# Column of the sums by TensorE and scalings moved into its constants, behind the Gram of a group-norm and attention kernel

## The chip, the cores and the metric

The kernel runs on all 8 cores of one Trainium2 chip, each core with one of the 8 images (128 x 128 pixels, 256 channels, f32). The metric is the device time of the slowest core in microseconds (us). Each timed kernel is run several times and the median counts; the kernel before has a median of 215.62 us.

## The reference

Two layers on x of shape (8, 128, 128, 256), each with a group norm (32 groups of 8 channels) in front:

```python
# layer 0: channel attention
xn = gn(x)                                  # (g - mean) / sqrt(var + eps), over H, W and the 8 channels
s = einsum('bcn,bnd->bcd', p, q)            # Gram of the normalized image, 256 x 256
m = softmax(s, axis=-1)
x = x + gamma * (q @ m) + xn
# layer 1: covariance pooling on a 48 x 48 crop of gn(x)
cov = centred Gram of the crop;  A = cov / trace
... five Newton-Schulz steps (ITER_N = 5) on 256 x 256 matrices, mean over a row, times sqrt(trace)
y = sigmoid(conv(relu(conv(y, w1) + b1), w2) + b2)      # on a 1 x 1 image: the middle taps only
x = x + y * gn(x)
```

The kernel never forms the normalized image. With N = 16384 pixels it computes the Gram G of the raw x and the channel sums s, and gets the mean m and r0 = 1/sqrt(var + eps) per group from s and the diagonal of G. The centred Gram is G - m_row * (s - N m)_col - s_row * m_col; the softmax's scores are its entries times r0 of the row and of the column.

## The kernel before, in words

**Stages.** While the image is loaded (32 groups of four image columns), ScalarE casts each group to f16 (`half_of`), VectorE forms the f16 remainder, and TensorE multiplies heads with heads and remainders into the banks G0 and G1 (L935, L936). The channel sums are formed partly by VectorE (`accd`, partly folded) and partly by TensorE in bank ROW, which ScalarE copies to `accp`. Then comes the stretch of the change: statistics, scores, softmax, the 256 x 256 weights Wm (L643), and from them the second group norm's statistics (L656 to L674) without another pass over the image. The crop's products follow (L972), their Gram (L999, L1000), the Newton-Schulz products (L872), the gate's two matrix-vector products (L880), and last the image times the final weights with the stores.

**Order of the work.** Every engine has its own list of instructions, written out by hand, and runs it in that order. Semaphores (`e["..."]`) tie them. `link` on VectorE makes the engine wait for its own last instruction. A table `CHAIN` (L72) fits filling steps into the stages; at `fill("asm")` etc. each engine issues its part of them. The letters are kinds of steps: R turns a pair of image columns of the last four groups by TensorE (8 transposes of f16, L840) and ScalarE copies the result to `xs` (L395); T does so in f32 with a remainder by VectorE; E is a product for a finished pair; S stages a pair for a transposing DMA. Stage "asm" has six R steps in the banks TP0, TP1, G0, G1, TP0, TP1, stage "rank" two R and two T.

**Behind the Gram, engine by engine.**
- TensorE (L940 to L956): three products for the sums in ROW (`onesf` or `share` times `accd`, `accp`), four transposes of pieces of G (L895 to L900), the diagonal's column sums into COL (L949), then `fill("asm")`, r0's row from a diagonal matrix (`row_from_diagonal`, L906), `fill("rank")`, `fill("max")`, seven matmuls that keep it busy (L912), the last T step, and then Wm's product with Sc.
- VectorE (L585 to L655): pieces of G, `dgm` (the masked diagonal blocks), Sc (`whole`, L555), the group sums of ROW (L592), the column `scol` of the sums (`row_to_column`, L535: the row times the identity, summed, twice), the group sums of the diagonal (L597), a scaling of both by 1/(GN N) (L598), mean squared, variance, its column (`column`: L529, L531), a row of negative means (L604), the columns mcol, nmcol, shcol, the identity times r0 (L611), two rank-one updates of Sc (L614, L617), the scores with their maxima (L624), nmx (L627).
- GpSimd: r0 as a power of the variance's column (L351), and the constants at the head (L333 to L348).
- ScalarE (L414 to L428): the copies of ROW and G0, the six copies of `fill("asm")`, then the exponential (L425), then the copies of "rank".

The order on ScalarE and on TensorE around the change:

```python
421  fill("asm")                     # ScalarE
423  act.wait_ge(e["expo"], 1)
425  nc.scalar.activation(V[:, k, :], scores[:, k, :], ACT.Exp, ...
950  last.then_inc(e["diag"], 1)     # TensorE
951  fill("asm")
952  row_from_diagonal("dgr0", MAT[:, 0:C], "r0row")
```

Of the kernel before, what the change touches and what calls it, by code (L numbers as in the profile page):

```python
# [12 lines left out]
N = H * W_  # L13
# [124 lines left out]
def build(nc, x, gamma, w1, b1, w2, b2, out):  # L138
# [5 lines left out]
    with ctx:  # L144
# [27 lines left out]
        ident16 = sb("ident16", [P, P], f16)  # L172
        ident2 = sb("ident2", [P, 2, P])
        ones16, share = sb("ones16", [P, QUADRANT], f16), sb("share", [P, P])
        i15 = sb("i15", [P, KB, C])
        mask = sb("mask", [P, KB, NG])
        nhalf, half = sb("nhalf", [P, KB]), sb("half", [P, 1])
# [4 lines left out]
        gst, gst1 = sb("gst", [P, 2, NG]), sb("gst1", [P, 2, NG])  # L182
        sqm, ve = sb("sqm", [P, NG]), sb("ve", [P, NG])
        dgr = sb("dgr", [P, KB, P])
        nm_row, s_row, ns_row = sb("nm_row", [P, C]), over(C), over(C)
        bz_row, beta, unused = sb("bz_row", [P, C]), over(C), sb("unused", [P, C])
        alpha = over(C)
        c0 = sb("c0", [P, NG])
        picks = sb("picks", [P, 2, KB, NG])
        mcol, nmcol, shcol, r0col = (sb(n, [P, KB]) for n in ("mcol", "nmcol", "shcol", "r0col"))  # L190
        scol, mwcol, qcol, alphacol = (sb(n, [P, KB]) for n in ("scol", "mwcol", "qcol", "alphacol"))
        mx, nmx, den = sb("mx", [P, KB]), sb("nmx", [P, KB]), sb("den", [P, KB])
        rden, acol = sb("rden", [P, KB]), sb("acol", [P, KB])
# [18 lines left out]
        def bank(name):  # L212
# [30 lines left out]
        scaled_pool, shifted_pool = sem("scaled_pool"), sem("shifted_pool")  # L243
        scaled_dve, shifted_dve = sem("scaled_dve"), sem("shifted_dve")
        e = {n: sem("e_" + n) for n in (
            "gsum_done gsum_read fold_d psum_read sums gram e0 e1 u0 u1 dgm diag ve r0 dgr0 r0row S Sc stat expo den W wsph wsp SW shw shw_read mw Q "
            "qrow ve1 r1 nb1 srow_ps cov c0e c1e cu0 cu1 td tr_ps itr trm sq covS cent A T0 y h1ps hb z zb ez dga alpha alpha_in q wfh "
            "wf beta").split()}
        block = ctx.enter_context(nc.Block())
# [80 lines left out]
        @block.gpsimd  # L330
        def _(pool):
            g = nc.gpsimd
            g.memset(ident[:, :], 0.0)  # L333
            g.memset(ones16[:, :], 1.0)
            g.memset(share[:, :], 1.0 / QUADRANT)
            g.memset(onesf[:, :], 1.0)
            g.memset(mask[:, :, :], 1.0)
            g.memset(nhalf[:, :], -0.5)
            g.memset(half[:, :], 0.5).then_inc(pool_const, 1)
            pool.wait_ge(pool_const, 1)  # L340
            g.affine_select(out=ident[:, :], in_=ident[:, :], compare_op=ALU.not_equal, fill=1.0, base=0,
                            pattern=[[-1, P]], channel_multiplier=1).then_inc(pool_const, 1)

            g.affine_select(out=mask[:, :, :], in_=mask[:, :, :], compare_op=ALU.is_ge, fill=0.0, base=0,
                            pattern=[[P, KB], [-GN, NG]], channel_multiplier=1).then_inc(pool_const, 1)
            pool.wait_ge(pool_const, 3)
            g.affine_select(out=mask[:, :, :], in_=mask[:, :, :], compare_op=ALU.is_ge, fill=0.0, base=GN - 1,
                            pattern=[[-P, KB], [GN, NG]], channel_multiplier=-1).then_inc(pool_const, 1)  # L348

            pool.wait_ge(e["ve"], 1)  # L350
            g.tensor_tensor(r0col[:, :], vecol[:, :], nhalf[:, :], ALU.pow).then_inc(e["r0"], 1)  # L351

            pool.wait_ge(e["wsph"], 1)
            g.tensor_tensor(wsp[:, :, 1, :], Wm[:, :, :], wsp[:, :, 0, :], ALU.subtract).then_inc(e["wsp"], 1)
            pool.wait_ge(e["ve1"], 1)
            g.tensor_tensor(r1col[:, :], vecol[:, :], nhalf[:, :], ALU.pow).then_inc(e["r1"], 1)

            pool.wait_ge(e["trm"], 1)
            g.tensor_tensor(sq[:, 0:1], trm[:, 0:1], half[:, :], ALU.pow).then_inc(e["sq"], 1)

            for i, P_next in enumerate((scores_v, V_v)):
                pool.wait_ge(mat_act, 3 * i + 1)
                pool.wait_ge(mat_dve, 3 * i + 1)
                g.tensor_copy(P_next[:, :, C:C + 1], Q_v[:, :, C:C + 1]).then_inc(column_moved, 1)

            pool.wait_ge(e["q"], KB)
            pool.wait_ge(e["alpha_in"], 1)
            for i, q in enumerate(EARLY_PAIRS[:POOL_EARLY]):
                pool.wait_ge(early_done, i + 1)
                dst = xs[:, 2 * q:2 * q + 2, :]  # L370
                g.tensor_tensor(dst, dst, both_rows(alpha), ALU.mult).then_inc(scaled_pool, 1)  # L371
                if i == 0:
                    pool.wait_ge(e["beta"], 1)
                pool.wait_ge(scaled_pool, i + 1)
                g.tensor_tensor(dst, dst, both_rows(beta), ALU.add).then_inc(shifted_pool, 1)  # L375
# [123 lines left out]
        def _(dve):  # L499
# [89 lines left out]
            dve.wait_ge(e["S"], 1)  # L589
            link(whole())  # L590
            dve.wait_ge(e["sums"], 1)
            v.reduce_sum(gst[:, 0, :], groups(ROW[:, 0:C]), AX.X)  # L592
            for last in row_to_column(scol, ROW[:, 0:C]):
                link(last)

            dve.wait_ge(e["diag"], 1)
            link(v.reduce_sum(gst[:, 1, :], groups(COL[:, C:2 * C]), AX.X))  # L597
            link(ts(gst[:, :, :], gst[:, :, :], 1.0 / (GN * N), None, ALU.mult))  # L598
            mean = gst[:, 0, :]
            link(tt(sqm[:, :], mean, mean, ALU.mult))  # L600
            link(stt(out=ve[:, :], in0=gst[:, 1, :], scalar=EPS, in1=sqm[:, :], op0=ALU.add, op1=ALU.subtract))
            column(vecol[:, :], ve[:, :]).then_inc(e["ve"], 1)

            ts(groups(nm_row[:, :]), spread(mean), -1.0, None, ALU.mult)  # L604
            link(column(mcol[:, :], mean))
            ts(nmcol[:, :], mcol[:, :], -1.0, None, ALU.mult)
            link(stt(out=shcol[:, :], in0=mcol[:, :], scalar=-float(N), in1=scol[:, :], op0=ALU.mult, op1=ALU.add))

            dve.wait_ge(e["r0"], 1)
            for k in range(KB):  # L610
                last = ts(dgr[:, k, :], ident[:, :], r0col[:, k:k + 1], None, ALU.mult)  # L611
            last.then_inc(e["dgr0"], 1)
            for k in range(KB):
                last = stt(out=Sc[:, k, :], in0=nm_row[:, :], scalar=shcol[:, k:k + 1], in1=Sc[:, k, :], op0=ALU.mult, op1=ALU.add)  # L614
            link(last)
            for k in range(KB):
                last = stt(out=Sc[:, k, :], in0=ROW[:, 0:C], scalar=nmcol[:, k:k + 1], in1=Sc[:, k, :], op0=ALU.mult,  # L617
# [40 lines left out]
            fill("max2")  # L658
            dve.wait_ge(e["qrow"], 1)
            link(v.reduce_sum(gst1[:, 1, :], groups(MAT[:, 0:C]), AX.X))  # L660
            link(ts(gst1[:, :, :], gst1[:, :, :], 1.0 / (GN * N), None, ALU.mult))
            ymean = gst1[:, 0, :]
            link(tt(sqm[:, :], ymean, ymean, ALU.mult))
            link(stt(out=ve[:, :], in0=gst1[:, 1, :], scalar=EPS, in1=sqm[:, :], op0=ALU.add, op1=ALU.subtract))
# [151 lines left out]
        def _(pe):  # L816
# [122 lines left out]

            pe.wait_ge(e["fold_d"], 1)  # L940
            pe.wait_ge(e["psum_read"], 1)
            mm(ROW[:, 0:C], onesf[:, :], accd[:, 0:C], start=True, stop=False)
            mm(ROW[:, 0:C], share[:, :], accp[:, 0:C], start=False, stop=False)
            mm(ROW[:, 0:C], share[:, :], accp[:, C:2 * C], start=False, stop=True).then_inc(e["sums"], 1)
            transposed_pieces(("e0", "e1", "u0")).then_inc(e["S"], 1)
            pe.wait_ge(e["dgm"], 2)
            for k in range(KB):
                for a in range(2):
                    last = mm(COL[:, C + k * P:C + (k + 1) * P], onesf[:, :], dgm[:, k, a, :], start=(a == 0), stop=(a == 1))  # L949
            last.then_inc(e["diag"], 1)  # L950
            fill("asm")
            row_from_diagonal("dgr0", MAT[:, 0:C], "r0row")
            fill("rank")
# [22 lines left out]
            pe.wait_ge(e["wsp"], 1)  # L976
            pe.wait_ge(e["Q"], 1)

            row_of(MAT[:, 0:C], lambda k: onesf[:, :], lambda k: Q[:, k, :]).then_inc(e["qrow"], 1)
            pe.wait_ge(e["shw_read"], 1)  # L980
            row_of(ROW[:, 0:C], lambda k: stat[:, 0, k, :], lambda k: Wm[:, k, :]).then_inc(e["mw"], 1)
            fill("sw")
# [123 lines left out]
```

## Time and profile before

| | |
|---|---|
| timed runs | 215.62 us median of 3 (215.38 to 216.01) |
| profiled execution | 214.74 us, span of its slowest core 212.9 us |
| spans of the 8 cores | 211.6 to 212.9 us |
| granted TensorE clock | 0.999 to 1.000 of full speed on every core |
| busy on the slowest core | TensorE 200.2 us (94%), VectorE 164.3 (77%), ScalarE 97.5 (46%), GpSimd 38.5 (18%) |

The span runs from the first to the last instruction of a core; the execution's own time is 1.8 us longer. Times within the trace count from the span's start. Busy time of TensorE is that of pipelined matmuls whose ends are modelled. In the rows PE is TensorE's matmuls, PEld its weight loads, DVE VectorE, ACT ScalarE, POOL GpSimd; L12 is a line of the kernel, which can be that of a helper.

### The profile page before, as it was taken

What the parts mean: (1) busy time and instruction counts of PE and PEld (TensorE: products, weight loads), DVE (VectorE), ACT (ScalarE), POOL (GpSimd) and SP (SyncE); (2) the same over time, 40 slices, a digit from 0 to 9 for tenths busy, and PEclk for the clock granted to TensorE, in tenths of its full rate; (3) what the DMA queues carried; (4) which work ended last, traced back from release to release, by engine and by line L of the source; (5) the groups of instructions that cost most, each with busy time, mean ns of one, the idle gap of its engine ahead of it and who ended that gap; (6) DMA issues with size and microseconds to landing.
All of it is one profiled execution on the core that took longest, in us unless ns stands there. A gap on an engine that the chain in (4) does not pass through costs nothing.

```text
span 212.9 us, 3787 instructions; the slowest of 8 cores (211.6 to 212.9 us)
## 1 busy us (share of the span) xinstructions
PE 200.2 (94%) x1513; PEld 143.6 (67%) x1513; DVE 164.3 (77%) x296; ACT 97.5 (46%) x148; POOL 38.5 (18%) x46
## 2 busy tenths in 40 slices
PE   2999789999999899999999999998999999999993
PEld 2743334444445767556856888897888888888882
DVE  4389799999983988699768496657389999985552
ACT  2455656756702693798872697776340000000000
POOL 3000000000000102100000101000029999990000
PEclk9999999999999999999999999999999999999999
DMA  6999999999999933008429379999975899999995
GB/s 130 259 287 346 331 337 336 328 346 304 261 193 209 212 80 97 0 0 102 87 55 182 74 138 213 184 213 211 179 149 215 324 373 340 326 347 339 349 333 224
DMA packets 63538, 47.97 MB, mean 225 GB/s; under 512 B 55712, under 2 KB 56224, under 8 KB 62112
## 3 DMA queue, kind: packets, MB, share of 16 engines
q1 hardware_dynamic: 61360, 41.17, 76.6%
q10 hardware_dynamic: 2160, 6.55, 9.0%
q8 instruction: 12, 0.20, 0.4%
q14 instruction: 6, 0.05, 0.1%
HBM read 17.30 MB, written 16.78 MB: 160 GB/s over the span
## 4 chain that ended last, share of the span: by engine, by line
PE 50%; DMA 7%; DVE 6%; ACT 2%; issue 1%; DVEq 0%
PE TP L851 13%; PE G L851 9%; DMA xs<-kept 7%; PE ROW L851 6%; PE X L851 4%; PE G L972 4%; PE X L972 2%; PE G L999 2%; PE MAT L851 2%; PE G L872 2%; PE G L1000 1%; PE X L872 1%; PE COL L880 1%; PE ROW L886 1%; DVE kept L518 1%; ACT V L425 1%
## 5 line engine op out<-in xcount | busy, mean ns | idle before, releaser
L935 PE MATMUL G<-parts 128*128 128x512 f16 x96 | 36.9, 385 | 1.7 <-DVE parts L574 1.7
L574 DVE TENSOR_TENSOR parts<-xs,parts 128x1024 f16<-128x1024 f32 x24 | 28.7, 1219 | 7.2 <-ACT parts L379 7.0
L379 ACT ACTIVATE parts<-xs 128x1024 f16<-128x1024 f32 x24 | 25.0, 1055 | 20.0 <-DMA xs<-in_x 18.0
L379 ACT ACTIVATE kept<-xs 128x512 f16<-128x512 f32 (+1 forms) x44 | 28.6, 699 | 7.0 <-DMA xs<-kept 3.9
L936 PE MATMUL G<-parts 128*128 128x384 f16 x96 | 31.5, 328 | 0.0
L518 DVE TENSOR_TENSOR kept<-xs,kept 128x512 f16<-128x512 f32 x36 | 23.1, 686 | 9.3 <-ACT kept L379 9.0
L371 POOL TENSOR_TENSOR xs<-xs,kept 128x512 f32<-128x512 f32 x13 | 16.5, 1271 | 27.5 <-DVE kept L794 27.5
L935 PEld LDWEIGHTS G<-parts 128*128 128x128 f16 x96 | 9.4, 98 | 16.5 <-issue 4.0
L851 PE MATMUL TP<-wsp,xs 128*128 128x256 f16 x168 | 20.3, 272 | 0.0
L851 PE MATMUL G<-wf,xs 128*128 128x256 f16 x168 | 19.5, 273 | 0.0
L379 ACT ACTIVATE xs<-TP 128x512 f32<-128x512 f32 (+2 forms) x20 | 13.3, 681 | 11.4 <-PE TP L851 8.4
L851 PEld LDWEIGHTS TP<-wsp,xs 128*128 128x128 f16 x168 | 16.4, 99 | 2.8
L851 PEld LDWEIGHTS G<-wf,xs 128*128 128x128 f16 x168 | 16.4, 98 | 1.9
L375 POOL TENSOR_TENSOR xs<-xs,kept 128x512 f32<-128x512 f32 x13 | 16.5, 1271 | 1.3 <-DVE kept L796 0.4
L851 PE MATMUL TP<-wf,xs 128*128 128x256 f16 x144 | 16.7, 273 | 0.0
L851 PEld LDWEIGHTS TP<-wf,xs 128*128 128x128 f16 x144 | 14.1, 98 | 1.6
L579 DVE TENSOR_TENSOR accd<-accd,xs 128x1024 f32<-128x1024 f32 x12 | 14.6, 1216 | 0.0
L351 POOL TENSOR_TENSOR r0col<-vecol,nhalf 128x2 f32<-128x2 f32 x1 | 0.7, 712 | 70.2 <-DVE vecol L531 70.2
L936 PEld LDWEIGHTS G<-parts 128*128 128x128 f16 x96 | 9.5, 99 | 5.5 <-issue 0.2
L812 DVE TENSOR_TENSOR xs<-G,kept 128x512 f32<-128x512 f32 x14 | 9.6, 689 | 3.8 <-PE G L851 3.7
L687 DVE TENSOR_TENSOR parts<-kept,parts 128x432 f16<-128x432 f32 (+1 forms) x12 | 10.1, 847 | 2.9 <-ACT parts L379 2.7
L935 PE MATMUL G<-kept 128*128 128x512 f16 x32 | 12.1, 380 | 0.0
(247 smaller groups left out, 337.6 us busy)
## 6 DMA issues: line engine op xcount, KB each, us to landing
xs<-in_x SPq DMA_DIRECT2D x11, 1024.0 KB, 28.6
out<-xs SPq DMA_DIRECT2D x18, 512.0 KB, 6.7
xs<-in_x SPq DMA_DIRECT2D x10, 512.0 KB, 11.9
out<-xs ACTq DMA_DIRECT2D x10, 512.0 KB, 8.0
out<-xs ACTq DMA_DIRECT2D x5, 256.0 KB, 3.9
out<-xs SPq DMA_DIRECT2D x3, 256.0 KB, 2.6
kept<-in_L_conv_w SPq DMA_DIRECT2D x2, 256.0 KB, 2.9
xs<-kept SPq DMA_TRANSPOSE x26, 5.1
```

The costliest lines, as they stand in the source:

```text
L371: g.tensor_tensor(dst, dst, both_rows(alpha), ALU.mult).then_inc(scaled_pool, 1)
L375: g.tensor_tensor(dst, dst, both_rows(beta), ALU.add).then_inc(shifted_pool, 1)
L379: copy = lambda o, i: nc.scalar.activation(o, i, ACT.Copy)
L518: tt(staged(i)[:, :, C:2 * C], xs[:, t0:t0 + 2, :], staged(i)[:, :, 0:C], ALU.subtract).then_inc(sl_done, 1)
L574: tt(half_of(gr)[:, :, C:2 * C], x_g, half_of(gr)[:, :, 0:C], ALU.subtract).then_inc(l_done, 1)
L579: tt(acc, acc, x_g, ALU.add).then_inc(accd_done, 1)
L687: tt(ghl[:, m, :, 1, c_0:c_0 + cn], g, ghl[:, m, :, 0, c_0:c_0 + cn], ALU.subtract).then_inc(gl_done, 1)
L812: tt(xs[:, 2 * q:2 * q + 2, :], obanks[i % OBANKS][:, :].rearrange("p (t c) -> p t c", t=2), both_rows(beta), ALU.add).then_inc(late_done, 1)
L851: last = mm(ps[:, t * C:(t + 1) * C], part(k, a)[:, 2 * q + t, :], w[:, k, b, :], start=(j == 0), stop=(j + 1 == len(terms)))
L935: mm(G0[:, :], h[:, 0:P], h, **io)
L936: last = mm(G1[:, 0:3 * P], h[:, P:C], h[:, P:2 * C], **io)
L972: last = mm(ps, wsp[:, k, w, m * P:(m + 1) * P], src, start=(j == 0), stop=(j + 1 == len(terms)))
```

## The change

- The constants `group_inv` (1/(GN N)) and `share_inv` (1/(GN N 32)) are set at the head by GpSimd. They take the place of `onesf` and `share` in the products of the sums, of the diagonal and of the second statistic's row, so the scalings of both statistics on VectorE (L598, L661) are gone.
- The column of the sums is no longer taken from the row by VectorE (L593): TensorE computes it into two columns of X0, six products of f32 with one moved column, behind the diagonal's sums and ahead of `fill("asm")`. It waits for VectorE's reduction of ROW ("whole"), which stands behind VectorE's reads of X0.
- The row of negative means is gone (L604): the first rank-one update reads the group means as a broadcast, and the sign and the scale stand in a new column `nshcol`. The identity times r0 stays on VectorE.

```diff
+        group_inv, share_inv = sb("group_inv", [P, P]), sb("share_inv", [P, P])
...
+            g.memset(group_inv[:, :], 1.0 / (GN * N))
+            g.memset(share_inv[:, :], 1.0 / (GN * N * QUADRANT))
...
-            v.reduce_sum(gst[:, 0, :], groups(ROW[:, 0:C]), AX.X)
-            for last in row_to_column(scol, ROW[:, 0:C]):
-                link(last)
+            v.reduce_sum(gst[:, 0, :], groups(ROW[:, 0:C]), AX.X).then_inc(e["whole"], 1)
 
             dve.wait_ge(e["diag"], 1)
             link(v.reduce_sum(gst[:, 1, :], groups(COL[:, C:2 * C]), AX.X))
-            link(ts(gst[:, :, :], gst[:, :, :], 1.0 / (GN * N), None, ALU.mult))
...
-            ts(groups(nm_row[:, :]), spread(mean), -1.0, None, ALU.mult)
             link(column(mcol[:, :], mean))
-            ts(nmcol[:, :], mcol[:, :], -1.0, None, ALU.mult)
-            link(stt(out=shcol[:, :], in0=mcol[:, :], scalar=-float(N), in1=scol[:, :], op0=ALU.mult, op1=ALU.add))
-
+            ts(nmcol[:, :], mcol[:, :], -float(GN * N), None, ALU.mult)
+            dve.wait_ge(e["scol"], 1)
+
+            link(stt(out=shcol[:, :], in0=mcol[:, :], scalar=-1.0 / GN, in1=X0[:, C:C + KB], op0=ALU.mult, op1=ALU.add))
+            ts(nshcol[:, :], shcol[:, :], -float(GN * N), None, ALU.mult)
             dve.wait_ge(e["r0"], 1)
             for k in range(KB):
                 last = ts(dgr[:, k, :], ident[:, :], r0col[:, k:k + 1], None, ALU.mult)
             last.then_inc(e["dgr0"], 1)
-            for k in range(KB):
-                last = stt(out=Sc[:, k, :], in0=nm_row[:, :], scalar=shcol[:, k:k + 1], in1=Sc[:, k, :], op0=ALU.mult, op1=ALU.add)
+            dve.wait_ge(e["dgr0"], 1)
+            for k in range(KB):
+                last = stt(out=groups(Sc[:, k, :]), in0=spread(mean), scalar=nshcol[:, k:k + 1], in1=groups(Sc[:, k, :]),
+                           op0=ALU.mult, op1=ALU.add)
...
-            link(ts(gst1[:, :, :], gst1[:, :, :], 1.0 / (GN * N), None, ALU.mult))
...
-            mm(ROW[:, 0:C], onesf[:, :], accd[:, 0:C], start=True, stop=False)
-            mm(ROW[:, 0:C], share[:, :], accp[:, 0:C], start=False, stop=False)
-            mm(ROW[:, 0:C], share[:, :], accp[:, C:2 * C], start=False, stop=True).then_inc(e["sums"], 1)
+            mm(ROW[:, 0:C], group_inv[:, :], accd[:, 0:C], start=True, stop=False)
+            mm(ROW[:, 0:C], share_inv[:, :], accp[:, 0:C], start=False, stop=False)
+            mm(ROW[:, 0:C], share_inv[:, :], accp[:, C:2 * C], start=False, stop=True).then_inc(e["sums"], 1)
...
-                    last = mm(COL[:, C + k * P:C + (k + 1) * P], onesf[:, :], dgm[:, k, a, :], start=(a == 0), stop=(a == 1))
+                    last = mm(COL[:, C + k * P:C + (k + 1) * P], group_inv[:, :], dgm[:, k, a, :], start=(a == 0), stop=(a == 1))
             last.then_inc(e["diag"], 1)
+            pe.wait_ge(e["whole"], 1)
+            for m in range(KB):
+                terms = [(accd, 0, group_inv), (accp, 0, share_inv), (accp, C, share_inv)]
+                for j, (acc, c_0, weight) in enumerate(terms):
+                    last = mm(X0[:, C + m:C + m + 1], acc[:, c_0 + m * P:c_0 + (m + 1) * P], weight[:, 0:1], start=(j == 0),
+                              stop=(j + 1 == len(terms)))
+            last.then_inc(e["scol"], 1)
             fill("asm")
...
-            row_of(MAT[:, 0:C], lambda k: onesf[:, :], lambda k: Q[:, k, :]).then_inc(e["qrow"], 1)
+            row_of(MAT[:, 0:C], lambda k: group_inv[:, :], lambda k: Q[:, k, :]).then_inc(e["qrow"], 1)
```

## Rows read from the trace of the kernel before

**Rows 1.** Chain of waits, 66 to 80 us: start, us, what.
```profile
71.00 0.44 DVE gst L597
...
73.53 0.48 DVE dgr L611 x2
...
75.86 0.42 DVE scores L624
...
76.66 0.17 DVE nmx L627
...
76.86 1.28 ACT V L425 x4
...
79.10 0.66 PE COL L831 x4
```

**Rows 2.** Timeline of ScalarE, 70.5 to 77: start, us, instruction [idle before <-releaser].
```profile
71.15 1.02 ACT L379 ACTIVATE xs<-TP 128x1024 f16<-128x1024 f16 x1 [3.06 <-PE TP L840]
72.07 1.02 ACT L379 ACTIVATE xs<-TP 128x1024 f16<-128x1024 f16 x1
...
74.78 1.98 ACT L379 ACTIVATE xs<-TP 128x1024 f16<-128x1024 f16 x2
76.86 0.60 ACT L425 ACTIVATE V<-scores,nmx,r0col 128x256 f32<-128x256 f32 x1
```

**Rows 3.** Timeline of all engines, 69 to 72.
```profile
69.43 0.97 PEld L949 LDWEIGHTS COL<-dgm,onesf 128*128 128x128 f32 x8 [0.47 <-DVE dgm L587]
...
70.07 0.42 DVE L592 TENSOR_REDUCE gst<-ROW 128x32 f32<-128x256 f32 x1
70.31 0.99 PEld L840 LDWEIGHTS TP<-ident,parts 128*128 128x128 f16 x16
...
70.83 0.08 DVE L535 DVE_READ_ACCUMULATOR2_ANT scol<- 128x1 f32 x1
...
71.46 0.20 DVE L598 TENSOR_SCALAR gst<-gst 128x64 f32<-128x64 f32 x1
```

**Rows 4.** Timeline of TensorE's weight loads at the gate's second product, 152 to 153.
```profile
152.00 0.97 PEld L880 LDWEIGHTS COL<-hid,kept 128*128 128x128 f32 x8
...
152.81 0.54 PEld L851 LDWEIGHTS MAT<-wsp,xs 128*128 128x128 f16 x5
```

**Rows 5.** Instructions of L880: durations in ns (least/median/most), first and last start.
```profile
L880 PE MATMUL COL<-hid,kept x8: 169/250/250, 152.1 to 152.8; 128*128 128x1 f32 x8
```

**Rows 6.** Timeline of all engines, 72 to 75.
```profile
72.23 0.45 PEld L840 LDWEIGHTS TP<-ident,parts 128*128 128x128 f16 x8
...
72.70 0.71 POOL L351 TENSOR_TENSOR r0col<-vecol,nhalf 128x2 f32<-128x2 f32 x1 [70.15 <-DVE vecol L531]
...
73.14 0.45 PEld L840 LDWEIGHTS TP<-ident,parts 128*128 128x128 f16 x8 [0.47 <-ACT xs L379]
...
74.07 0.71 PE L906 MATMUL MAT<-dgr,onesf 128*128 128x128 f32 x4 [0.30 <-DVE dgr L611]
```

**Rows 7.** Timeline of all engines at the second statistic, 86 to 88.
```profile
86.91 0.16 DVE L672 TENSOR_TENSOR nb<-r1col,bzcol 128x2 f32<-128x2 f32 x1
...
87.22 0.71 ACT L441 ACTIVATE kept<-X,nb,r1col 128x432 f32<-128x432 f32 x1 [0.74 <-PE X L972]
```

**Rows 8.** Busy time by stretch: stretch, us, each engine's busy us (instructions), clock, DMA share, GB/s.
```profile
79.10:112.00 32.90, 32.82 (x213) 21.24 (x214) 26.37 (x55) 24.92 (x41) 1.86 (x2) 1.00 0.32 57
```

**Rows 9.** Chain of waits, 128 to 146.
```profile
128.58 0.39 ACT Q L379
...
129.83 15.71 DMA xs<-kept x3
```

**Rows 10.** Timeline of all engines at the head, 1 to 4.
```profile
1.15 0.20 POOL L336 MEMSET onesf<- 128x128 f32 x1
...
2.31 0.24 POOL L347 TENSOR_SCALAR_AFFINE_SELECT mask<-mask 128x64 f32<-128x64 f32 x1
2.60 0.48 DVE L560 MEMSET dgW<- 128x512 f32 x1
```

More of the change, by code:

```diff
@@ L184, in build @@
         dgr = sb("dgr", [P, KB, P])
-        nm_row, s_row, ns_row = sb("nm_row", [P, C]), over(C), over(C)
+        s_row, ns_row = over(C), over(C)
         bz_row, beta, unused = sb("bz_row", [P, C]), over(C), sb("unused", [P, C])
@@ L189, in build @@
         picks = sb("picks", [P, 2, KB, NG])
-        mcol, nmcol, shcol, r0col = (sb(n, [P, KB]) for n in ("mcol", "nmcol", "shcol", "r0col"))
+        mcol, nmcol, shcol, nshcol, r0col = (sb(n, [P, KB]) for n in ("mcol", "nmcol", "shcol", "nshcol", "r0col"))
         scol, mwcol, qcol, alphacol = (sb(n, [P, KB]) for n in ("scol", "mwcol", "qcol", "alphacol"))
@@ L245, in build @@
         e = {n: sem("e_" + n) for n in (
-            "gsum_done gsum_read fold_d psum_read sums gram e0 e1 u0 u1 dgm diag ve r0 dgr0 r0row S Sc stat expo den W wsph wsp SW shw shw_read mw Q "
+            "whole scol gsum_done gsum_read fold_d psum_read sums gram e0 e1 u0 u1 dgm diag ve r0 dgr0 r0row S Sc stat expo den W wsph wsp SW shw shw_read mw Q "
             "qrow ve1 r1 nb1 srow_ps cov c0e c1e cu0 cu1 td tr_ps itr trm sq covS cent A T0 y h1ps hb z zb ez dga alpha alpha_in q wfh "
```

## The prediction

> **What bounds the kernel now.** I read the page first (TensorE busy 94% of the span, its clock at full speed throughout), then the chain of waits around the edited lines, then the timeline of each engine there, because the chain names one releaser at a time. From the end of the Gram to the softmax the chain runs on VectorE alone: the group sums of the diagonal start at 71.00, the scaling of the identity by r0 at 73.53, the scores at 75.86, the negated maxima at 76.66, and ScalarE's exponential starts at 76.86 [rows 1]. Read alone, that says that each VectorE instruction taken out there is time won.
>
> ScalarE's own timeline says something else. Ahead of the exponential it has six copies of 128x1024 f16 in its program order (stage "asm", the transposed pieces of the last four groups). It idles 3.06 us until TensorE has made the first piece, starts at 71.15, starts the next at 72.07, and is never idle until the sixth ends at 74.78 + 1.98 = 76.76 [rows 2]. Starts are 0.92 apart (72.07 - 71.15); the sixth starts near 75.72, so the exponential could have started near 75.72 + 0.92 = 76.64 at the earliest. It started at 76.86. VectorE is the later of two chains, by 0.22 us only. And the second chain begins at TensorE: its first transposes follow straight behind the diagonal's sums, with a weight load at 70.31 [rows 3], and the first copy follows 0.84 us behind that load.
>
> **What is taken off VectorE.** The two masked reductions that turn the sums into a column go; the last part starts at 70.83 and the diagonal's reduction follows at 71.00 [rows 3]. Without them it waits for TensorE's diagonal sums. Their eight weight loads span 69.43 to 70.40 and the last matmul is done near 70.6, so the reduction starts near 70.63: 0.37 won. The scaling at L598 goes too: it starts at 71.46 and the next instruction 0.23 later (0.195 of work and a link), so 0.23 won. The variance's column is then ready 0.60 earlier, GpSimd's power starts at 72.10 instead of 72.70 [rows 6], and the identity's scaling at 72.93 instead of 73.53. The row of negative means leaves (0.20 of VectorE's time), the scaled shcol column comes in (0.17 plus a link), so the short operations before the scaling also keep pace. The wait for the new column is covered: it is asked for near 72.5 and, as below, done near 72.0. The rank-one update reads a broadcast instead of a row: same element count; bounded by the sister line with a broadcast at 0.42 against 0.48 for the row form, and at worst one more link, 0.1; I take 0.05 for the link ahead of it. Sc is ready near 75.2 instead of 75.7.
>
> **What is put on TensorE.** Behind the diagonal's sums and ahead of the "asm" transposes stand now a wait for VectorE's reduction of the sums ("whole") and six f32 products of one moved column. An f32 product is two load/matmul pairs in the trace: the diagonal's four products have eight loads [rows 3]. So twelve pairs.
> - The wait: that reduction runs 70.07 to 70.49 [rows 3]; with 0.06 for the semaphore the first load is at 70.55, where TensorE now loads at 70.31: 0.24.
> - The products: the head's matrix-vector product is the same form, 128x1 f32. Eight of its loads begin at 152.00 and the next line's load stands at 152.81 [rows 4], 0.101 a pair; twelve cost 1.22. Bounds: nothing, if the loads hid wholly beside other work, and 12 x 0.250 = 3.0 if the median duration of one were its pace [rows 5]. I take 0.101, as it is this very form in a row.
>
> So the first transpose's load moves from 70.31 to 71.77, by 1.46. Everything queued behind on TensorE moves with it: the pieces, r0's row, then the pieces and transposes of stage "rank". Who waits for them decides.
>
> **ScalarE.** Its first copy moves to 72.61 and it then works without a pause, as before. The fifth piece needs the bank of the first copy and the sixth that of the second; TensorE loads for them at 72.23 and 73.14 [rows 6], far ahead of the copies that read them (74.78 and 75.72), and both sides move alike. The exponential can start at 76.64 + 1.46 = 78.10, against 76.86 now: **+1.24**.
>
> **VectorE's gain.** r0's row stands behind the sixth piece on TensorE: its loads move from 74.07 to about 75.05 (sixth piece from 73.14 to 74.60, plus 0.45 of loads), its end to 75.05 + 0.71 = 75.8 [rows 6]. The scores need it, so they start at about 75.9, as now (75.86), though Sc is 0.5 earlier: the whole gain is lost to this row, and the negated maxima are ready near 76.8. They are no longer what the exponential waits for.
>
> **Behind it.** From the exponential the chain goes by ScalarE to a copy that frees a bank for TensorE's last transpose (79.10) [rows 1], and from there TensorE is busy 32.82 of 32.90 us up to 112.00 [rows 8], so a shift at 79.10 stays. Near 129 the chain leaves it: ScalarE waits for TensorE until 128.58, and three transposing DMAs in a row take it from 129.83 to 145.54 [rows 9]. The ring of staged pairs starts from work that TensorE released, so it moves with it. After it come the gate's scalars and products back to back. I expect nothing to be given back.
>
> **The second statistic.** The scaling L661 goes, the same form as L598: 0.23. What it feeds is nb1, which runs 86.91 to 87.07; ScalarE's first use at 87.22 had waited for TensorE's crop product [rows 7]. Hidden by that product: 0 won; if that cover were gone, -0.23.
>
> **At the head.** GpSimd gets two more memsets of 128x128 ahead of its constants. One shows 0.20, so at most 0.4 and, as they overlap, about 0.2. Its last constant is done at 2.31 + 0.24 = 2.55; VectorE, which uses it next, is held by its own memset from 2.60 to 3.08 [rows 10]. Covered, both ways of counting (2.95 at worst). Without that cover TensorE's warm-up would start by as much later, and the real work behind it waits for the loads. The constants' values cost TensorE nothing: same shapes.
>
> **Sum.** +0.24 (wait) + 1.22 (twelve pairs) - 0.22 (what ScalarE had in hand) = +1.24. The profiled execution took 214.74 us, with a span of 212.9; it would become 215.98. It is 0.88 under the median of the timed runs, so on the median: 215.62 + 1.24 = **216.9**, a ratio of 1.0058.
>
> The Trainium skill, "TensorE: Matmul & The Clock Gate", section "Back-to-back issue gap", gives matmuls of 1 to 64 moved columns a floor of about 25 ns. An estimate from this floor is 12 x 0.025 = 0.30 for the products, and the sum would be +0.32 or 215.9. The row of the matrix-vector product is four times that; the section "LDWEIGHTS" under the same title of the Trainium skill (columns over 1.2, about 107 ns for 128) fits this row [rows 4].
>
> **Rivals.**
> - **The loads hide.** The new products slip beside the diagonal's matmuls or the wait and cost next to nothing. For: loads are pulled ahead of running matmuls in [rows 3] (70.31 while the diagonal's last one still runs). Against: the same form, in a row with other work ready behind it, is paced by its loads [rows 4]. Then only the wait is left: 76.64 + 0.24 = 76.88, +0.02, or 215.6. Chance 0.06. (The Trainium skill's floor, from "Back-to-back issue gap", is a case of it, at most 215.9.)
> - **Taken up later.** The staged ring, or another wait that a DMA ends, gives part of the shift back. For: 15.7 us of the chain are DMA [rows 9]. Against: each starts from work released by TensorE. If half is given back: 215.62 + 0.6 = 216.2, within the margin. Chance 0.09.
> - **The chain as it reads: faster.** ScalarE's copies are not a bound, the pieces being ready early enough, and what VectorE loses counts in full, at r0's scaling and again at nb1. Place: the start of the exponential; it decides if that start follows the negated maxima, and r0's row isn't held by the transposes. -0.60 - 0.23 = -0.83, or 214.8. For: the chain names VectorE on every step [rows 1]. Against: ScalarE ended 0.10 before the exponential, with no pause [rows 2]. Chance 0.05.
> - **Products at their duration**, not pipelined: 3.0 + 0.24 - 0.22 = +3.0, or 218.6. Against: [rows 4]. Chance 0.03.
>
> **Numbers.** Forecast 0.77, its own range 216.4 to 217.3 (0.1 each for semaphores, pace of the pairs and the pick of ScalarE's earliest start, and the scatter of the timed runs, 215.38 to 216.01). A difference of 0.3%, 0.65 us, is about what can be told from none. Slower 0.77 + 0.03 = 0.80; same 0.06 + 0.09 = 0.15; faster 0.05. The range of 8 in 10 reaches toward the second rival on the low side: 216.1 to 217.5.
>
> **What would show it.** After the change: twelve records for X0 with one column right behind the diagonal's sums, about 0.10 apart, the first near 70.55; ScalarE's first copy of a piece near 72.6, with its idle time before it near 4.5 instead of 3.06; the exponential near 78.1, directly behind the last copy, and the negated maxima a good microsecond earlier; the scores still waiting for r0's row. The forecast is wrong if the exponential starts before 77.5, or if it starts at 78.1 and the span doesn't grow by more than a microsecond.

## The result, and the profile after

The changed kernel took 217.76 us (median of 5 runs, 217.27 to 218.12), the kernel before 215.38 in the same measurement: ratio 1.0108, 95% interval 1.0067 to 1.015. It is slower, as forecast, but by 2.4 us and not by 1.24. The profiled execution took 218.0 us with a span of 215.9 on its slowest core, core 0. In this document a median is that of all runs, while a ratio leaves out the slow ones (over 1.5% above the fastest of their kernel, or with one die longer at a lower clock), so the two can differ a little.

The stretch that the change touches came out as forecast. First the chain of waits of the changed kernel (start, us, what). Where [rows 1] had VectorE from 71.00 to 76.86, TensorE's products and ScalarE's six copies now stand. From the sixth copy this chain goes straight to TensorE's next transposes at 80.06; the exponential, which stands behind the same copy on ScalarE, starts beside them:

```profile
71.20 1.16 PE COL L951 x8
72.36 1.46 PE X L957 x12
73.82 0.48 PE TP L842 x8
...
74.41 5.61 ACT xs L382 x6
80.02 0.04 issue
80.06 0.66 PE TP L833 x4
```

The timeline of the same core shows the pieces of it:

```profile
71.20 0.97 PEld L951 LDWEIGHTS COL<-dgm,group_inv 128*128 128x128 f32 x8 [0.47 <-DVE dgm L590]
71.84 0.42 DVE L595 TENSOR_REDUCE gst<-ROW 128x32 f32<-128x256 f32 x1
72.32 0.30 PEld L957 LDWEIGHTS X<-group_inv,accd 128*128 128x128 f32 x2
...
73.57 0.99 PEld L842 LDWEIGHTS TP<-ident,parts 128*128 128x128 f16 x16
...
74.41 1.94 ACT L382 ACTIVATE xs<-TP 128x1024 f16<-128x1024 f16 x2 [4.54 <-PE TP L842]
74.61 0.48 DVE L612 TENSOR_SCALAR dgr<-ident,r0col 128x128 f32<-128x128 f32 x2
77.56 0.42 DVE L627 CUSTOM_DVE_ANT_0 scores<-Sc,MAT 128x256 f32<-128x256 f32 x1 [0.63 <-PE MAT L908]
78.36 0.16 DVE L630 SCALAR_TENSOR_TENSOR nmx<-mx,r0col 128x2 f32<-128x2 f32 x1
...
79.84 0.64 ACT L428 ACTIVATE V<-scores,nmx,r0col 128x256 f32<-128x256 f32 x1
```

Counted from the diagonal's first weight load (69.43 in [rows 3], 71.20 here), the first piece's load moved from 0.88 to 2.37, ScalarE's first copy from 1.72 to 3.21, and the exponential from 7.43 to 8.64: **+1.21**. ScalarE's idle time ahead of the copies grew from 3.06 [rows 2] to 4.54. The negated maxima are done 1.3 us ahead of the exponential, and the scores wait for r0's row.

But core 0 was late before any of this: the diagonal's load itself stood 1.77 us later than on core 6 in [rows 3]. Busy time by stretch in the load stage, core 0, changed kernel (columns as in [rows 8]):

```profile
24.00:27.00 3.00, 0.94 (x5) 0.50 (x6) 2.23 (x2) 2.69 (x4) 0.00 (x0) 0.96 1.00 341
27.00:30.00 3.00, 3.00 (x10) 1.15 (x9) 3.00 (x4) 2.06 (x3) 0.00 (x0) 0.50 1.00 355
```

and the timeline there:

```profile
23.48 0.33 PE L938 MATMUL G<-parts 128*128 128x384 f16 x1
23.69 2.00 ACT L382 ACTIVATE parts<-xs 128x1024 f16<-128x1024 f32 x2 [4.04 <-DMA xs<-in_x]
24.77 1.23 DVE L577 TENSOR_TENSOR parts<-xs,parts 128x1024 f16<-128x1024 f32 x1 [2.70 <-ACT parts L382]
26.06 0.39 PE L937 MATMUL G<-parts 128*128 128x512 f16 x1 [2.25 <-DVE parts L577]
```

TensorE waited 2.25 us for group 8, the first one that lies in a load of 1 MB; 0.7 us behind its end the granted clock falls to 0.50 (1.2 GHz), for 3.4 us. In core 0 of the kernel before the same wait was 0.75 us, and none of its eight cores lost the clock in this stage:

```profile
25.16 0.39 PE L935 MATMUL G<-parts 128*128 128x512 f16 x1 [0.75 <-DVE parts L574]
```

The stage lies 40 us ahead of the changed lines. So the question for the experiments was not where the 1.2 us are, but whether the other microsecond belongs to the change.

### The profile page after: what moved, and what is told of

It reads as the page before. It is cut to its first block, busy times and chain, and to the rows that moved or that the text cites. A ratio compares the mean times of both kernels' runs of the same rounds, so it can differ in the third digit from the quotient of the medians.

```text
span 215.9 us, 3805 instructions; the slowest of 8 cores (213.1 to 215.9 us)
## 1 busy us (share of the span) xinstructions
PE 203.0 (94%) x1525; PEld 145.3 (67%) x1525; DVE 163.7 (76%) x290; ACT 97.2 (45%) x148; POOL 38.8 (18%) x48
## 4 chain that ended last, share of the span: by engine, by line
PE 72%; DMA 16%; DVE 4%; ACT 4%; SPq 2%; issue 1%; DVEq 0%; ACTq 0%
PE TP L853 13%; PE G L937 10%; PE G L853 9%; DMA xs<-in_x 8%; PE G L938 8%; DMA xs<-kept 7%; PE ROW L853 5%; PE X L853 4%; PE G L981 4%; ACT xs L382 3%; PE X L981 2%; SPq L300 2%; PE ROW L929 2%; PE G L1008 2%; PE MAT L853 2%; PE G L874 2%
## 5 line engine op out<-in xcount | busy, mean ns | idle before, releaser
L937 PE MATMUL G<-parts 128*128 128x512 f16 x96 | 37.8, 394 | 2.8 <-DVE parts L577 2.8
L938 PE MATMUL G<-parts 128*128 128x384 f16 x96 | 32.2, 336 | 0.0
```

Of the source, the lines that this page charges most:

```text
L937: mm(G0[:, :], h[:, 0:P], h, **io)
L938: last = mm(G1[:, 0:3 * P], h[:, P:C], h[:, P:2 * C], **io)
```

## The experiments

In the tables "stretch" is the time from the diagonal's first weight load to the exponential, the same on all cores of a profile within 0.01 us. A spell of 3.4 us at half clock (the expectations call it a half-clock window) takes a core's mean granted clock to 0.992, so I count in all runs the cores with a mean under 0.9955 ("half-clock cores"); single runs above 230 us are left out of these counts. The count doesn't tell where in a run the spell lay; that shows only in the profiles.

### Is the rest the change's? Four kernels beside the kernel before

**after_again**: the changed kernel, unedited.

> The changed kernel once more. In its first profile the stretch from the diagonal's first weight load to the exponential grew by 1.21 us on every core, but the diagonal itself came 0.5 us later in the median of the cores, and two cores had 3.4 us at half clock near 26 us, where TensorE waits for loads. Theory A (the change costs 1.2 to 1.3 us, the rest is where the loads leave the clock in the runs that were drawn): the stretch is 8.65 again, such half-clock windows are found in runs of the kernel before too, and the ratio over all runs is nearer 1.006 than 1.011. Theory B (the change itself, by its two memsets or its layout, makes TensorE lose the clock during the loads): such windows only in the changed kernel, ratio 1.011 again.

**scalings_only**:

```diff
-            v.reduce_sum(gst[:, 0, :], groups(ROW[:, 0:C]), AX.X).then_inc(e["whole"], 1)
+            v.reduce_sum(gst[:, 0, :], groups(ROW[:, 0:C]), AX.X)
+            for last in row_to_column(scol, ROW[:, 0:C]):
+                link(last)
...
-            pe.wait_ge(e["whole"], 1)
-            for m in range(KB):
...
```

> The changed kernel with the sums' column taken by VectorE as before: scalings stay in the constants, no row of negative means, no products of one column on TensorE. Theory A: diagonal's load to exponential 7.44 - 0.22 = 7.22, now held by ScalarE's copies and no longer by VectorE; time 0.999 of the kernel before. If the chain of waits were the whole truth (VectorE alone), 7.44 - 0.43 = 7.0. Theory B: the memsets and the layout are still in, so time 1.004 or more and half-clock windows during the loads.

**column_only**: the six products and the wait ahead of them put into the kernel before, with `onesf` and `share` for weights:

```diff
+            pe.wait_ge(e["whole"], 1)
+            for m in range(KB):
+                terms = [(accd, 0, onesf), (accp, 0, share), (accp, C, share)]
...
```

> The kernel before with the column alone moved to TensorE (six products of one column and the wait ahead of them, in the old constants); scalings and the row of negative means stay on VectorE, no new memsets. Theory A: diagonal's load to exponential 8.65, as in the changed kernel, since ScalarE's copies hold it; time 1.006. Theory B: the same stretch, but no half-clock windows during the loads beyond those of the kernel before, time 1.006 where the changed kernel has 1.011.

**head_only**:

```diff
+            g.memset(group_inv[:, :], 1.0 / (GN * N))
+            g.memset(share_inv[:, :], 1.0 / (GN * N * QUADRANT))
```

> The kernel before with nothing but the two new constants set at the head by GpSimd (unused). Theory A: stretch 7.44, time 1.000. Theory B: time 1.004 to 1.005, with half-clock windows near 25 us on some core in most runs.

| kernel | median us | ratio to before (95%) | stretch | half-clock cores |
|---|---|---|---|---|
| before | 215.57 | | 7.44 | 20 of 264 |
| after_again | 218.03 | 1.0088 (1.0046 to 1.013) | 8.65 | 10 of 96 |
| scalings_only | 214.94 | 0.9977 (0.9937 to 1.0016) | 7.25 | 11 of 96 |
| column_only | 216.45 | 1.0073 (1.0034 to 1.0111) | 8.65 | 11 of 96 |
| head_only | 215.79 | 0.9999 (0.9959 to 1.0039) | 7.44 | 6 of 96 |

The whole of the longer stretch is the column on TensorE: 8.65 with the column alone, 7.25 without it. Theory B falls: the memsets alone do nothing to the time that shows (0.9999), and half-clock cores are found in the kernel before too, 7.6% against 10.4% in the changed one. The three kernels of this table with the new constants have 27 of 288 (9.4%), the two without 31 of 360 (8.6%). But the repeat did not bring the changed kernel down to the 1.006 of theory A: its ratio is 1.0088, and the medians differ by 2.46 us again. In runs without a half-clock core the kernel before has a median of 215.17 (21 runs) and the changed one 216.55 (6 runs): +1.38; the means of the same runs differ by 1.74. In the first measurement four of the changed kernel's five runs had one or two half-clock cores, and in all four the slowest core was one of them.

scalings_only also shows that VectorE's share was small. I had expected 7.22 by ScalarE's copies or 7.0 by the chain of waits. On its slowest core, at 69.17 for the diagonal's load, the two come together:

```profile
74.52 1.98 ACT L382 ACTIVATE xs<-TP 128x1024 f16<-128x1024 f16 x2
...
76.22 0.16 DVE L630 SCALAR_TENSOR_TENSOR nmx<-mx,r0col 128x2 f32<-128x2 f32 x1
76.42 0.60 ACT L428 ACTIVATE V<-scores,nmx,r0col 128x256 f32<-128x256 f32 x1
```

The exponential follows the maxima by 0.04, so this run didn't tell the two apart; one below does.

### Taking the lottery out of the load stage, and moving the products

**before_loads**, **after_loads**, **scalings_loads**: groups 8 and 9 in two loads of 512 KB, in the kernel before, in the changed one, and in scalings_only:

```diff
-ALONE = (0, 1, 2, 3, 4, 5, 6, 7, GROUPS - 2, GROUPS - 1)
+ALONE = (0, 1, 2, 3, 4, 5, 6, 7, 8, 9, GROUPS - 2, GROUPS - 1)
```

> The kernel before, with groups 8 and 9 of the image loaded by two DMAs of 512 KB instead of one of 1 MB. In every profile so far TensorE waits for group 8, the first one in a load of 1 MB, by 0.5 to 2.4 us near 24 us, and the half-clock windows of 3.4 us follow the longest of these waits. Theory A (what the first measurement showed above 1.25 us was drawn there, not made by the change): the wait near 24 us shrinks by about 1.5 us or is gone, no half-clock windows near 25 us, the diagonal comes 0.5 to 1 us earlier and the time is 0.995 to 0.998. Rival: the loads are a bound of the whole stage, the wait only moves to a later group; windows and time as before.

> The changed kernel with the same two smaller loads. Theory A: without the lottery of the load stage the changed kernel stands 1.25 to 1.5 us over the kernel before with the same loads (ratio of the two 1.006 to 1.007); diagonal's load to exponential 8.65. Theory B (the change costs 2.3 us): 2.3 us over it, ratio 1.011.

> The changed kernel with the column taken by VectorE again (scalings in the constants, no row of negative means) and the two smaller loads. Theory A: 0.2 under the kernel before with the same loads, stretch 7.25, ratio to the kernel before 0.993 to 0.997: a version under both kernels. Rival: only the 0.2 of the stretch, 0.999, if the loads give nothing.

**products_in_gap**: the changed kernel with stage "asm" cut in two:

```diff
-CHAIN = [("asm", "RRRRRR", GRAM_BANKS), ...
+CHAIN = [("asm", "RRRR", GRAM_BANKS), ("asm2", "RR", GRAM_BANKS), ...
...
+            fill("asm")
             pe.wait_ge(e["whole"], 1)
             for m in range(KB):
...
             last.then_inc(e["scol"], 1)
-            fill("asm")
+            fill("asm2")
```

> The changed kernel with the six products moved behind the fourth piece of stage asm, where TensorE waits for ScalarE anyway, and on VectorE the identity's scaling ahead of the wait for the column. Theory A (the cost is that ScalarE's copies start late): first copy 1.72 us after the diagonal's first load as in the kernel before, no pause in the copies, exponential 7.45 after the diagonal's load (now held by Sc, which waits for the column), time 1.000. Rival (TensorE's extra 1.2 us cost wherever they stand, since it is the busiest engine): stretch near 8.6, time 1.006.

| kernel | median us | ratio to before (95%) | stretch | half-clock cores |
|---|---|---|---|---|
| before | 217.06 | | | 45 of 264 |
| before_loads | 214.95 | 0.9925 (0.9892 to 0.9958) | 7.43 | 2 of 96 |
| after_loads | 216.64 | 0.9995 (0.9961 to 1.0029) | 8.65 | 1 of 96 |
| scalings_loads | 215.20 | 0.9944 (0.9905 to 0.9983) | 7.25 | 2 of 88 |
| products_in_gap | 217.80 | 1.0048 (1.0005 to 1.009) | 7.62 | 20 of 88 |

With the smaller loads there are far fewer half-clock cores, and the kernel before gains 0.75%. Not all of the gain is the clock: its cores without such a spell have a median span of 213.0 in this measurement, those of before_loads 212.3. The two spells that the profiles of before_loads and scalings_loads show lie near 150 us and not in the load stage. Waits do not vanish either: on core 0 the matmul of the next group waits 0.58, and the diagonal's load comes 0.2 us earlier in the mean of the cores (68.54 against 68.76 in the profile of the kernel before), not the 0.5 to 1 that I expected. But group 8 is early: on core 0 of before_loads its weight load stands at 23.30 after a wait of 0.31, where that of the kernel before had waited 1.19 and that of the changed kernel 2.69 us:

```profile
23.30 0.10 PEld L935 LDWEIGHTS G<-parts 128*128 128x128 f16 x1 [0.31 <-DVE parts L574]
```

The pair after_loads and before_loads prices the change: 1.69 us between the medians. scalings_loads is under the kernel before, but by its loads: its median is 0.25 over before_loads, and not 0.2 under it as expected, although its stretch is 7.25.

products_in_gap is the test of why the products cost what they do. They are the same twelve pairs, behind the fourth piece instead of ahead of the first. Two waits had to move with them: VectorE scales the identity ahead of its wait for the column, and TensorE's seven matmuls that keep it busy wait until VectorE has read it. Its slowest core, diagonal's load at 71.66:

```profile
73.39 1.94 ACT L382 ACTIVATE xs<-TP 128x1024 f16<-128x1024 f16 x2 [3.06 <-PE TP L843]
74.39 0.30 PEld L959 LDWEIGHTS X<-group_inv,accd 128*128 128x128 f32 x2
...
78.28 0.42 DVE L628 CUSTOM_DVE_ANT_0 scores<-Sc,MAT 128x256 f32<-128x256 f32 x1 [0.15 <-DVE Sc L621]
...
79.28 0.60 ACT L429 ACTIVATE V<-scores,nmx,r0col 128x256 f32<-128x256 f32 x1 [0.29 <-DVE nmx L631]
```

ScalarE waits 3.06 us for the first piece again, as in [rows 2], and the stretch falls from 8.65 to 7.62: 1.03 of the 1.21 us came from the place of the products, ahead of ScalarE's first copy. The 0.17 over my 7.45 are the column, for which Sc waits. The rival (the same cost wherever they stand) falls, and not for this stretch alone: from the exponential to the crop's first product this kernel has 8.71, as the kernel before, where the changed kernel has 8.76. So up to the crop the change costs 0.18 with the products here and 1.26 with them there. Its time can't be held against the others: it had 20 half-clock cores of 88, and in its profile TensorE waited up to 3.10 us for group 8.

### Slope, wait, and who holds the exponential at 7.25

**twice_loads**: after_loads with the six products issued twice. **wait_loads**: scalings_loads with `pe.wait_ge(e["whole"], 1)` ahead of `fill("asm")`. **five_loads**: scalings_loads with one copy less ahead of the exponential:

```diff
-CHAIN = [("asm", "RRRRRR", GRAM_BANKS), ("rank", "RRTT", MAX_BANKS), ...
+CHAIN = [("asm", "RRRRR", GRAM_BANKS), ("rank", "RRRTT", MAX_BANKS), ...
```

**small_loads**: the kernel before with the first 16 groups in loads of 512 KB.

> The changed kernel with the smaller loads and the six products issued twice over (24 load/matmul pairs, the second six overwrite the first). Theory A (each pair on TensorE ahead of the pieces costs its pace, in full, to the end): stretch from the diagonal's load to the exponential 8.65 + 1.21 = 9.86, time 1.2 to 1.5 us over the changed kernel with the same loads. Theory C (what the changed kernel loses beyond its 1.26 us of stretch, some 0.4 us, is a constant of a later stage and not of the shift): exactly 1.2. Theory D (the staged ring adds a fifth of any shift): 1.5, and the stretch from the trace's product to the gate near 37.2.

> Column by VectorE, scalings in the constants, smaller loads, and on TensorE the wait for VectorE's reduction of the sums ahead of stage asm, without any products. Theory A: the first piece's load moves by 0.24 and ScalarE's copies with it, stretch 7.25 + 0.24 = 7.49, time +0.2 on the same kernel without the wait (215.2), which is within the margin. Rival (a wait that short is hidden in TensorE's queue): stretch 7.25.

> Column by VectorE, scalings in the constants, smaller loads, and one of the six pieces moved from stage asm to stage rank, so that ScalarE has five copies ahead of the exponential. Theory A (ScalarE's copies hold the exponential at 7.25): now VectorE holds it, stretch 7.0 (7.43 less the 0.43 of VectorE's two removed instructions). The copy is made behind the exponential instead, so the crop's start gains at most 0.2 or nothing. Rival (VectorE's chain holds it already): stretch 7.25.

> The kernel before with the first 16 groups loaded by DMAs of 512 KB each. Theory A: no wait for group 8 and no half-clock window, as with groups 8 and 9 alone, time 0.990 to 0.995. Rival: more DMAs of half the size load slower on the whole, and waits come later: 0.995 to 1.0.

In this measurement most cores of every kernel had a mean granted clock of 0.87. The medians were 235.29 us for the kernel before, 239.12 for twice_loads (ratio 1.0177), 237.44 for five_loads (1.0101) and 234.76 for wait_loads; they are not compared with those of the other tables, and only stretches on cores at full clock are read. Two cores of five_loads were, up to the exponential: 7.26 and 7.24. The expected 7.0 did not come, ScalarE now idles, and the row names the holder:

```profile
73.28 1.05 ACT L382 ACTIVATE xs<-TP 128x1024 f16<-128x1024 f16 x1
74.98 0.16 DVE L630 SCALAR_TENSOR_TENSOR nmx<-mx,r0col 128x2 f32<-128x2 f32 x1
75.18 0.60 ACT L428 ACTIVATE V<-scores,nmx,r0col 128x256 f32<-128x256 f32 x1 [0.84 <-DVE nmx L630]
```

So without the column on TensorE it is VectorE that holds the exponential, at 7.25, with ScalarE's copies close behind; and the scalings and the row of negative means were worth 0.19 us of stretch to VectorE, not 0.43.

twice_loads had two cores at full clock up to there. Their stretches were 10.30 and 10.76 instead of 9.86, for a reason that no theory held. On core 4, diagonal's load at 67.92, the 24 load/matmul pairs and the first piece:

```profile
69.05 0.30 PEld L957 LDWEIGHTS X<-group_inv,accd 128*128 128x128 f32 x2 [0.15 <-DVE gst L595]
...
71.64 1.62 PEld L842 LDWEIGHTS TP<-ident,parts 128*128 128x128 f16 x16
```

and its busy time by stretch:

```profile
70.00:72.00 2.00, 2.00 (x21) 2.00 (x22) 1.04 (x6) 0.00 (x0) 0.71 (x1) 0.97 1.14 210
72.00:75.00 3.00, 3.00 (x31) 3.00 (x29) 2.39 (x8) 2.21 (x3) 0.00 (x0) 0.50 1.15 214
```

Up to the first piece the slope can be read: its load stands 3.72 behind the diagonal's, 1.35 more than the 2.37 of the changed kernel, for an expected 1.21. Then the clock fell to 0.50, at 71.87 on this core and at 71.32 on the other, during the last of the pairs, with TensorE busy on products of one column before it; the rest of the stretch is at that clock. Why it fell is not shown: it is one execution, in which the other six cores ran at 0.81 in this stage. wait_loads had no core at full clock in its profile and stays inconclusive; small_loads gave 0.9981 (0.9954 to 1.0007) at the lower clock, no more than that.

### Where the last 0.4 us are

**after_loads_2**, **before_loads_2**: the pair again. **column_loads**: column_only with the smaller loads. **products_late**: before_loads with six unused products of one column ahead of the crop:

```diff
             fill("sw")
+            for m in range(KB):
+                for j, c_0 in enumerate((0, 2 * P, 4 * P)):
+                    mm(X0[:, C + m:C + m + 1], accd[:, c_0 + m * P:c_0 + (m + 1) * P], onesf[:, 0:1], start=(j == 0), stop=(j == 2))
```

> The changed kernel with the smaller loads, again. Its stretches up to the trace's product grew by 1.21 + 0.05 us in every profile, its cores' spans by 1.7. Theory E (the staged pairs' DMAs answer a shift ahead of them with a longer stretch of their own): trace's product to gate 37.1 to 37.3 in the mean of the cores, against 36.9 without the products. Theory F (that was scatter): 36.8 in both. In both theories the time outside the span is 2.07, 0.1 more than without the two new constants.

> The kernel before with the smaller loads, again: the partner of the run above. Theory E: trace's product to gate 36.7 to 36.9, cores 1.6 to 1.7 under the changed kernel with the same loads. Theory F: 36.8 in both, cores 1.3 to 1.4 under it. Time outside the span 1.97.

> The kernel before with the smaller loads and the column alone on TensorE, in the old constants, scalings on VectorE: stretch diagonal to exponential 8.65. If the 0.1 us outside the span belong to the new constants, 1.97 here; if to TensorE's products, 2.07. Time 0.1 under the changed kernel with these loads, or the same.

> The kernel before with the smaller loads and six unused products of one column on TensorE right ahead of the crop's products instead of behind the diagonal: TensorE is busy without a pause there, so the shift is 12 x 0.101 = 1.21, some 9 us later than the change's. The output is the same. Stretch diagonal to exponential 7.43, exponential to crop 8.71 + 1.21. Theory E: trace's product to gate 37.1 to 37.3 again and 1.5 us in all. Theory F: 36.8, and 1.2 us in all.

| kernel | median us | stretch | exponential to crop | trace's product to gate, mean of cores | outside the span |
|---|---|---|---|---|---|
| after_loads_2 | 216.72 | 8.65 | 8.76 | 36.87 | 2.10 |
| before_loads_2 | 215.57 | 7.43 | 8.71 | 37.03 | 2.00 |
| column_loads | 217.49 | 8.65 | 8.76 | 37.32 | 1.97 |
| products_late | 217.20 | 7.43 | 9.97 | 36.76 | 1.96 |

"Crop" is the crop's first product, "gate" is VectorE's reading of the gate's second product. "Outside the span" is a run's time less the span of its slowest core, as a mean over its runs (standard error 0.01 to 0.02). The second pair differs by 1.15 us. Theory E is not borne out: the staged DMAs' stretch is no longer after a shift in this pair (36.87 against 37.03), nor behind a shift of 1.26 (36.76). But column_loads has 37.32, which lies in the theory's range, so I take the differences for scatter between profiles and can't exclude one or two tenths. The 0.1 outside the span goes with the new constants (2.07 and 2.10 in the changed kernel with smaller loads, 1.97 with the column alone; 2.12 in head_only, 1.96 in the kernel before beside it). What in two memsets and two tiles makes it is not shown. products_late shows that where TensorE is the bound, twelve pairs cost their pace: 9.97 - 8.71 = 1.26 for an expected 1.21:

```profile
85.44 1.42 PEld L985 LDWEIGHTS X<-onesf,accd 128*128 128x128 f32 x12
86.70 1.06 PEld L972 LDWEIGHTS X<-xs,wsp 128*128 128x128 f16 x6
```

Two medians missed what was expected. products_late is 1.63 over before_loads_2, for 1.2 (theory F) or 1.5 (theory E). column_loads was to be 0.1 under after_loads_2 or the same, and is 0.77 over. It had 7 half-clock cores of 96, though its loads are the smaller ones; in the runs without one the two medians are 216.84 and 216.66.

The sum of what has a place is 1.21 (stretch) + 0.05 (exponential to crop) + 0.10 (outside the span) = 1.36 us. The two pairs gave 1.69 and 1.15, 1.42 in the mean; their scatter leaves room for some tenths either way, and I settle on no more than that. The cores without a half-clock spell leave the same room: their median spans differ by 1.7 in the first pair and 1.3 in the second, and by 1.75 between after_again and the kernel before beside it, where 1.26 has a place. The rest, up to half a microsecond, stays open.

With the loads as they were, no version of the change beats the kernel before clearly. before_loads, which has nothing of the change, beats both kernels: 0.9925 (0.9892 to 0.9958) and, repeated, 0.9943 (0.9911 to 0.9974).

## Why the prediction was right or wrong

- **The wait, 0.24: right.** The first product's load stands 72.32 - 71.20 = 1.12 behind the diagonal's, where the piece's load stood at 0.88.
- **Twelve pairs, 1.22: right.** 73.57 - 72.32 = 1.25. The rivals that hide them or charge their full duration fall. The floor of about 25 ns for few moved columns (the Trainium skill, "TensorE: Matmul & The Clock Gate", "Back-to-back issue gap") does not set the pace of these pairs, which is 0.104; the rows show their weight loads back to back at it.
- **ScalarE, +1.24 at the exponential: right**, 1.21 in every profile of the changed kernel at full clock, and the exponential starts directly behind the last copy. The first copy came 1.49 later (expected 1.46), so ScalarE had 0.28 in hand where I read 0.22.
- **VectorE's gain lost to r0's row: right in kind.** The scaling of the identity came 0.69 earlier (3.41 behind the diagonal's load, from 4.10; expected 0.60), the scores 0.07 (6.36, from 6.43), behind a wait of 0.63 for r0's row.
- **"Nothing given back", right; "nothing added", wrong by 0.05.** On core 0 the exponentials took 0.64 us each, 0.60 in [rows 2], but that is not the cause, as the copy behind them starts 1.17 behind the first (1.19 before). From 80.06 TensorE now works without a pause through its transposes and the matmuls that keep it busy, where the kernel before waited for a copy at 79.10; what makes the 0.05 is not shown. The second statistic's scaling won nothing, as forecast: scalings_only has 8.72 from the exponential to the crop.
- **The head, right in the span and wrong by 0.1 outside it.** A cost of the new constants, which head_only shows, was in no term.
- **The step that failed: "on the median: 215.62 + 1.24".** It took everything ahead of the changed lines as a constant, because all eight cores of the profile before ran at full clock. They don't always: 7.6 to 17% of the kernel before's cores, by measurement, had such a spell of half clock, and such a core was 2 us longer (214.4 against 212.4 in the median, where after_again was measured). The time is that of the slowest of eight cores, so one such spell is enough. I put the recorded 2.4 us down as about 1.4 of the change and about 1.0 of the load stage, its waits and these spells; my range allowed for the scatter of three runs, 0.6 us, and ended at 217.5. This split is inferred. For it: the gap shrank to 1.69 and 1.15 where the smaller loads took most spells away. Against a mere matter of luck: twelve more runs of the changed kernel again had 2.46 between the medians, with 10.4% of half-clock cores against 7.6%, so why this gap came twice is not shown. No wait of this stage was among my rows, though the page before shows ScalarE waiting 18.0 us for loads.
- **The rival of the other side (faster by VectorE's chain)** falls by the stretch: 8.65. "Taken up later" falls too: from the crop to the trace's product every profile at full clock has 31.25 us, with the shift or without, and the staged stretch behind it is not shorter by the 0.6 that this rival needs.

## What to carry to other kernels

Before work is moved to another engine, look who is queued behind its new place: here 1.49 us on TensorE stood ahead of the first of six copies on ScalarE, which had only 0.28 us in hand, while four pieces further back the same products cost 0.18. A chain of waits names one releaser; the runner-up has to be read from the other engines' timelines. And the time of the slowest of eight cores carries a lottery of its own from stages that no change touches: count the cores with a lower mean clock in many runs before a difference of 1 us is put down to an edit.

## What the runs showed of the hardware

- TensorE's clock fell to 1.2 GHz for 3.4 us behind waits for group 8 of 1.94, 2.01, 2.25, 2.47 and 2.89 us (five cores, in three profiles), but not behind others of 1.98, 2.11, 2.41 and 3.10 us. So the length of the wait alone does not decide, and it is not the longest waits that the spells followed, as the expectation of before_loads has it. The longest wait, on core 0 of products_in_gap:

```profile
26.47 0.39 PE L938 MATMUL G<-parts 128*128 128x512 f16 x1 [3.10 <-DVE parts L578]
```

and the stretches around it, at full clock:

```profile
24.00:27.00 3.00, 0.53 (x3) 0.31 (x4) 1.81 (x2) 2.59 (x3) 0.00 (x0) 1.00 1.06 360
27.00:30.00 3.00, 2.42 (x14) 1.09 (x12) 3.00 (x4) 2.17 (x3) 0.00 (x0) 1.00 0.95 309
```

- Splitting the one load of 1 MB into two of 512 KB took the half-clock cores from 45 of 264 to 2 of 96, and, repeated, from 46 of 280 to 3 of 96; column_loads had 7 of 96.
- The clock also fell at the end of 24 load/matmul pairs of one column in a row, on both cores of that profile that were at full clock. Around 12 such pairs it did not, on any of the 64 cores of eight profiles. The cause of the fall is not shown.
- f32 products of one moved column, each pair with its own weight load, stood 0.104 us a pair apart in the changed kernel and 0.105 in products_late, with the loads back to back.
- The kernels with two more constants set at the head have 2.07 us or more outside the span, those without 2.01 or less; within the span head_only shows no cost.
